# Half slices in two buffers, and GpSimd's long operations spread over the batches

### What is the reference?

```python
z = relu(einsum('bsh,bhk->bsk', hidden, Wd) + bd)      # B 16, S 512, H 512, K 128
y = hidden + einsum('bsk,bkh->bsh', z, Wu) + bu
h = (y - mu) * rsqrt(var + EPS) * g + b

def act_qdq(x):                                        # one scale for the whole tensor
    qmax = 2.0 ** (ACT_BITS - 1) - 1.0                 # 16 bits
    scale = maximum(max(abs(x)) / qmax, 1e-12)
    return clip(round(x / scale), -qmax - 1.0, qmax) * scale

def lpbq_dequant(w):                                   # 4 bits, one scale for 32 weights
    wb = w.reshape(O, I // BLOCK, BLOCK)
    s = maximum(max(abs(wb), axis=-1) / qmax, 1e-12)
    return (clip(round(wb / s), -qmax - 1.0, qmax) * s).reshape(O, I)

x1 = act_qdq(h)
up = act_qdq(x1 @ lpbq_dequant(w_up).T)                # I 1536
gate = act_qdq(x1 @ lpbq_dequant(w_gate).T)
sig = fixed_qdq_u16(sigmoid(gate))
gate = act_qdq(gate * sig)
out = x + act_qdq(gate * up) @ lpbq_dequant(w_down).T
```

### Which lines change?

- The buffers `prep` and `stage` become two sets of half the columns (HS = 768). The eight slices become sixteen halves, prepared one, two, one, one, two, one, ... in groups 12 to 23; half h is loaded in the group behind the one that prepares half h - 2, where before a slice was loaded in the group that used it.
- The gate weights' GpSimd work is at most one long operation in a batch: multiplication in batches 5, 7, 9, subtraction in 6, 8, 10. The six rounds move from batches 9 to 14 to batches 8 to 13.
- In a batch with a round VectorE adds two y tiles before it evacuates the lower halves.
- The maximum over partitions of the gate's scales moves from batch 3 to batch 2.
- The down weights of batch 2 get a place of their own and are loaded early, z of batch 1 gets another PSUM bank, some loads of the start change places, and 24 matmuls instead of 32 fill the time at the end of the adapter.

```diff
@@ -35,6 +35,8 @@
 NEG_BOUND = 0.28
 PARTS = 3
 NSG = B // 2 * NG
+HS = SL // 2
+NHS = 4 * NSL
 MARGIN = -36000.0
 
@@ -106,8 +108,9 @@
         wu_hi, wu_lo = [carve(hmem, 65536 + n * 24576, 2 * NSL * SL, F16).rearrange("p (a b) -> p a b", b=SL)
                         for n in range(2)]
         assert A0 == slot(B)
-        prep = [carve(hmem, a, SL, F32) for a in (77824, 83968, 102400)] + [carve(hmem, 108544, SL, I16)]
-        stage = [carve(hmem, 83968 + n * 3072, SL, F16) for n in range(2)]
+        prep = [[carve(hmem, a + p * 3072, HS, F32) for a in (77824, 83968, 102400)] +
+                [carve(hmem, 108544 + p * 1536, HS, I16)] for p in R2]
+        stage = [[carve(hmem, 83968 + p * 3072 + n * 1536, HS, F16) for n in range(2)] for p in R2]
 
         nat = [[carve(hmem, at + p * 8192, 2048, F32) for p in R3] for at in (slot(11), 65536)]
@@ -126,6 +129,13 @@
         nat_m, nat_s, nat_t, nat_r, nat_c = zip(small(hmem, slot(10), 1)[:3] + [carve(arena, 43008 + n * NS * 4, NS, F32) for n in R2], small(hmem, 90112, 2))
         xin = [mem3(arena, p * 8192, ST, H) for p in R4]
         wdn = [mem3(arena, 32768 + p * 2048, HK, KB) for p in R2]
+        wdn.append(wgs[:, 0, 2048:3072].bitcast(F32).rearrange("p (a b) -> p a b", a=HK))
+
+        def z_place(b):
+            return ptr + 3 if b == 1 else pz
+
+        def wd_place(b):
+            return b if b < 3 else (b - 3) % 2
         wup = [carve(arena, 36864 + p * 2048, H, F32) for p in R2]
         bup = [arena[0:PARTS, (40960 + p * 1024) // 4:(41984 + p * 1024) // 4].bitcast(BF16) for p in R2]
         zsb = [carve(hmem, p * 2048, S, F32) for p in R2]
...
@@ -232,11 +242,16 @@
         e_in, e_uq, e_oq, e_hi, e_split, e_first = pair("e_in"), sem("e_uq"), sem("e_oq"), sem("e_hi"), sem("e_split"), sem("e_first")
         e_mm, e_tile, x_in, res_ok, o_stored = sem("e_mm"), sem("e_tile"), pair("x_in"), pair("res_ok"), pair("o_stored")
-        part_at = {9: 0, 10: 1, 11: 2}
-        round_at = {9 + r: (r // 2, r % 2) for r in range(2 * NG)}
+        quant_at = {4 + 2 * p: p for p in range(NG)}
+        values_at = {5 + 2 * p: p for p in range(NG)}
+        lower_at = {6 + 2 * p: p for p in range(NG)}
+        round_at = {8 + r: (r // 2, r % 2) for r in range(2 * NG)}
         quant_dve, quant_act = (0, 2, 6, 14), (1, 3, 7, 15, 13, 5, 12, 4, 8, 9, 10, 11)
-        slice_at = {12: 0, 13: 1, 15: 2, 16: 3, 18: 4, 19: 5, 21: 6, 22: 7}
+        halves_at = {12 + 3 * n + c: h for n in range(4) for c, h in enumerate(((4 * n,), (4 * n + 1, 4 * n + 2), (4 * n + 3,)))}
+
+        def half_slice(w, h):
+            return w[:, h // 2, h % 2 * HS:(h % 2 + 1) * HS]
         maxima_at = {4: (0, 1), 5: (2,), 6: (3,), 7: (4, 5)}
         m_order = (1, 6, 2, 5, 7, 3, 4)
         m_first = (1, 2, 6, 5, 7, 3, 4)
@@ -301,7 +316,7 @@
             def load_wd(b):
                 p = profile(b)
-                sp.dma_start(wdn[b % 2], wd_dn[bass.ds(p, 1)].rearrange("a p (k n) -> p (a k) n", n=KB)).then_inc(in_z[b % 2], 16)
+                sp.dma_start(wdn[wd_place(b)], wd_dn[bass.ds(p, 1)].rearrange("a p (k n) -> p (a k) n", n=KB)).then_inc(in_z[wd_place(b)], 16)
             def load_col(b):
                 p = profile(b)
@@ -317,19 +332,25 @@
             def load_x_in(b):
                 sp.dma_start(xin[b % 4], x[b].rearrange("(t p) h -> p t h", p=P)).then_inc(in_x[b % 4], 16)
-            def load_slice(s):
-
-                if s > 0:
-                    sp.wait_ge(prep_lo, NG + s)
-                if s > NSL:
-                    for n in range(2):
-                        sp.dma_start(wdn_scr[n][:, (s - 1 - NSL) * SL:(s - NSL) * SL], stage[n]).then_inc(wdn_out, 16)
-                    sp.wait_ge(wdn_out, 32 * (s - NSL))
-                sp.dma_start(prep[0], wtr[bass.ds(s, 1)].rearrange("a p n -> p (a n)")).then_inc(prep_in, 16)
-                for dst, rows in ((prep[1], r_rows), (prep[2], s_rows)):
+            def load_half(h):
+
+                s, cs, p = h // 2, slice(h % 2 * HS, (h % 2 + 1) * HS), h % 2
+                if h >= 2:
+                    sp.wait_ge(prep_lo, NG + h - 1)
+                if h >= NHS // 2 + 2:
+                    spill_half(h - 2)
+                    sp.wait_ge(wdn_out, 32 * (h - 1 - NHS // 2))
+                sp.dma_start(prep[p][0], wtr[s][:, cs]).then_inc(prep_in[p], 16)
+                for dst, rows in ((prep[p][1], r_rows), (prep[p][2], s_rows)):
                     for q in range(4):
-                        src = rows[bass.ds(s, 1), q, :].partition_broadcast(BLK)
-                        sp.dma_start(dst[32 * q:32 * q + 32, :], src.rearrange("r a n -> r (a n)")).then_inc(prep_in, 16)
+                        sp.dma_start(dst[32 * q:32 * q + 32, :],
+                                     rows[s, q, cs].partition_broadcast(BLK)).then_inc(prep_in[p], 16)
+
+            def spill_half(h):
+
+                at = (h - NHS // 2) * HS
+                for n in range(2):
+                    sp.dma_start(wdn_scr[n][:, at:at + HS], stage[h % 2][n]).then_inc(wdn_out, 16)
             load_xT(0)
             sp.wait_ge(ids_in, 16)
@@ -337,20 +358,18 @@
             load_col(0)
             load_xT(1)
             load_wd(1)
+            load_col(1)
             sp.wait_ge(bias_ok, 1)
             sp.dma_start(b_scr, bias_part).then_inc(bias_out, 16)
             load_x_in(0)
             load_xT(2)
+            load_wd(2)
             load_y(0)
-            load_col(1)
             load_y(1)
             load_x_in(1)
-            load_blocks(0, 0, [0])
             load_col(2)
             load_x_in(2)
-            load_blocks(0, 0, [1])
-            sp.wait_ge(z_done, 1)
-            load_wd(2)
+            load_blocks(0, 0, [0, 1])
 
             for b in range(B):
@@ -397,11 +416,14 @@
                     load_blocks(1, 2, ((0,), (1, 2))[n - 6])
                 if n == 11:
                     spill_scales()
-                if n in slice_at:
-                    load_slice(slice_at[n])
+                    load_half(0)
+                    load_half(1)
+                for h in halves_at.get(n - 1, ()):
+                    load_half(h + 2)
                 if n > 0:
                     store_gate(n - 1, 0)
             store_gate(NSG - 2, 1)
+            load_half(NHS - 1)
             store_gate(NSG - 2, 0)
             for q in (2, 5):
                 sp.wait_ge(p_done[q], 2 * NSG)
...
@@ -539,11 +561,11 @@
                     last = nc.gpsimd.tensor_tensor(blocks[1], by_kt(nat[0][p], kt), blocks[0], ALU.subtract)
                 last.then_inc(prep_lo, 1)
-            def w_lower(s):
-
-                pool.wait_ge(prep_hi, NG + s + 1)
-                hi, lo = (wu_hi[:, s, :], wu_lo[:, s, :]) if s < NSL else stage
-                nc.gpsimd.tensor_tensor(lo, prep[0], hi, ALU.subtract).then_inc(prep_lo, 1)
+            def w_lower(h):
+
+                pool.wait_ge(prep_hi, NG + h + 1)
+                hi, lo = [half_slice(w, h) for w in (wu_hi, wu_lo)] if h < NHS // 2 else stage[h % 2]
+                nc.gpsimd.tensor_tensor(lo, prep[h % 2][0], hi, ALU.subtract).then_inc(prep_lo, 1)
             def rstd(b):
                 pool.wait_ge(var_ok, b + 1)
@@ -554,16 +576,16 @@
             pool.wait_ge(const_ok, 10)
             for b in range(B):
                 rstd(b)
-                if b + 2 in part_at:
-                    part_lower(part_at[b + 2])
-                if b + 3 in part_at:
-                    part_values(part_at[b + 3])
-                if b == 3:
+                if b in lower_at:
+                    part_lower(lower_at[b])
+                if b in values_at:
+                    part_values(values_at[b])
+                if b == 2:
                     all_max(smax_ok, 1, k("smax0"), k("sall0"), sall_ok)
             all_max(hm_ok, 1, k("hm"), k("hma"), hma_ok)
             all_max(smax_ok, 2, k("smax1", 2), k("sall1", 2), sall_ok)
-            for s in range(2 * NSL):
-                w_lower(s)
+            for h in range(NHS):
+                w_lower(h)
             all_max(gm_ok, 1, k("gm", 2), k("gma", 2), gma_ok)
             pool.wait_ge(flag_ok, 1)
             flag = pool.value_load(flag_sb[0:1, 0:1], min_val=0, max_val=1)
@@ -592,17 +614,17 @@
                 nc.scalar.activation(hi[:, :, 0:512], part_ps[0], ACT.Copy, scale=4.0)
                 nc.scalar.activation(hi[:, :, 512:896], part_ps[1], ACT.Copy).then_inc(part_hi_ok, 1)
-            def w_upper_u(s):
-
-                act.wait_ge(prep_w, NG + s + 1)
-                hi = wu_hi[:, s, :] if s < NSL else stage[0]
-                nc.scalar.activation(hi, prep[0], ACT.Copy).then_inc(prep_hi, 1)
+            def w_upper_u(h):
+
+                act.wait_ge(prep_w, NG + h + 1)
+                hi = half_slice(wu_hi, h) if h < NHS // 2 else stage[h % 2][0]
+                nc.scalar.activation(hi, prep[h % 2][0], ACT.Copy).then_inc(prep_hi, 1)
             def relu(b):
                 act.wait_ge(in_c[b % 4], 16 * (b // 4) + 16)
```

(71 more changed lines are left out.)

### What does the profiler show before the change?

One profiled execution on the slowest core, in us unless ns is written; L12 is line 12 of the kernel. 1 busy time (PEld: TensorE's weight loads), 2 busy tenths in 40 slices (PEclk: granted clock), 3 DMA queues, 4 the chain that ended last, 5 costly groups with the idle time before them and its releaser, 6 DMA issues.

```text
span 1747.7 us, 20197 instructions
## 1 busy us (share of the span) xinstructions
PE 1677.7 (96%) x7508; PEld 759.3 (43%) x7508; DVE 1206.4 (69%) x1409; ACT 789.8 (45%) x644; POOL 74.5 (4%) x53
## 2 busy tenths in 40 slices
PE   7988989999999898999999999999999999999999
PEld 2344444444444433444444444444444444444444
DVE  3795678898877875788888788888545345445543
ACT  1465566423332431588777787777212112112110
POOL 0033000000010100000000000000000000000000
PEclk8989999999999999999999999999999999999999
DMA  8654302543456457687777777778737546565652
GB/s 308 241 186 173 131 1 96 216 170 121 150 184 205 156 180 225 254 287 259 251 259 247 254 253 254 258 241 280 272 137 296 192 184 248 198 228 197 243 206 103
DMA packets 96811, 364.65 MB, mean 209 GB/s; under 512 B 10162, under 2 KB 10722, under 8 KB 77042
## 3 DMA queue, kind: packets, MB, share of 16 engines
q1 hardware_dynamic: 88258, 347.14, 56.7%
q10 hardware_dynamic: 8496, 16.78, 2.6%
HBM read 217.72 MB, written 146.17 MB: 208 GB/s over the span
## 4 chain that ended last, share of the span: by engine, by line
PE 70%; DVE 10%; DMA 8%; issue 5%; ACT 3%; SPq 2%; POOL 1%; DVEq 0%; POOLq 0%; ACTq 0%
PE psum L1454 9%; PE psum L1455 9%; PE psum L1453 9%; PE psum L1548 7%; PE psum L1550 7%; PE psum L1549 7%; PE psum L1497 5%; PE psum L1498 5%; PE psum L1499 5%; DMA hmem<-up_scr 4%; DMA hmem<-s_scr 4%; SPq L332 1%; PE psum L1374 1%; PE psum L1361 1%; DVE hmem L935 1%
## 5 line engine op out<-in xcount | busy, mean ns | idle before, releaser
L1454 PE MATMUL psum<-hmem 128*128 128x512 f16 x768 | 291.3, 379 | 0.0
L1455 PE MATMUL psum<-hmem 128*128 128x512 f16 x768 | 291.3, 379 | 0.0
L1453 PE MATMUL psum<-hmem 128*128 128x512 f16 x768 | 291.2, 379 | 0.0
L1548 PE MATMUL psum<-hmem 128*128 128x512 f16 x752 | 285.3, 379 | 3.0 <-DVE hmem L1302 3.0
L1550 PE MATMUL psum<-hmem 128*128 128x512 f16 x752 | 285.3, 379 | 0.0
L1549 PE MATMUL psum<-hmem 128*128 128x512 f16 x752 | 285.2, 379 | 0.0
L1497 PE MATMUL psum<-hmem,wgs 128*128 128x512 f16 x672 | 258.4, 385 | 24.5 <-DVE hmem L1078 14.1
L804 ACT ACTIVATE wgs<-hmem,K 128x2048 int16<-128x2048 f32 x48 | 96.1, 2002 | 390.9 <-DMA hmem<-up_scr 384.7
L1498 PE MATMUL psum<-hmem,wgs 128*128 128x512 f16 x672 | 258.8, 385 | 0.0
L1499 PE MATMUL psum<-hmem,wgs 128*128 128x512 f16 x672 | 258.4, 384 | 0.0
L1297 DVE SCALAR_TENSOR_TENSOR hmem<-wgs,K 128x2048 int16<-128x2048 int16 x47 | 110.4, 2349 | 89.2 <-ACT wgs L804 87.6
(11 more groups left out here) (163 smaller groups left out, 2052.7 us busy)
## 6 DMA issues: line engine op xcount, KB each, us to landing
gate_scr<-hmem SPq DMA_DIRECT2D x48, 1024.0 KB, 4.6
hmem<-gate_scr SPq DMA_DIRECT2D x48, 1024.0 KB, 7.7
hmem<-up_scr SPq DMA_DIRECT2D x48, 1024.0 KB, 7.3
up_scr<-hmem SPq DMA_DIRECT2D x47, 1024.0 KB, 4.8
hmem<-x_in SPq DMA_DIRECT2D x32, 1024.0 KB, 7.9
wgs<-g_scr SPq DMA_DIRECT2D x48, 512.0 KB, 4.8
hmem<-xT_in SPq DMA_DIRECT2D x16, 1024.0 KB, 5.5
out<-hmem ACTq DMA_DIRECT2D x15, 1024.0 KB, 5.7
```

Of the source, the lines that this page charges most:

```text
L1453: T.matmul(half[m % 2][:, o, :], hi, ah, start=(kt == 0), stop=False)
L1454: T.matmul(half[m % 2][:, o, :], hi, al, start=False, stop=False)
L1455: last = T.matmul(half[m % 2][:, o, :], lo, ah, start=False, stop=(kt == HK - 1))
L1548: T.matmul(half[u][:, t, :], ah, hi, start=first, stop=False)
```

### What were the times without the change?

| | us |
|---|---|
| median of 3 runs | 1749.47 |
| lowest and highest | 1748.03, 1753.69 |
| the profiled execution's own time | 1749.95 |
| its span in the trace | 1747.7 |
| TensorE matmuls busy | 1677.7 (96%) |
| VectorE busy | 1206.4 (69%) |
| ScalarE busy | 789.8 (45%) |
| GpSimd busy | 74.5 (4%) |

### Faster or slower?

Change in run time: -2.7%.

The changed kernel takes 1703.16 us (median of 4 runs, 1701.19 to 1704.42) against 1749.38 us for the kernel before in the same runs (1748.03 to 1753.69). The ratio is 0.9731, 95% interval 0.9711 to 0.975: 46.2 us faster.

A forecast was written before the change was run, and what follows sets the result against it. The prediction took TensorE as the limit of the gate products where nothing disturbs it. From 1749.5 us it took 28 us for the products and 16 us for the adapter, giving 1705.5, so 1706 us, range 1692 to 1726.

The forecast's parts named there:

- The products, 28 us of a loss of 32: Gate products: two buffer sets, asked about one group earlier, end VectorE's slice wait; 28 of 32 us gained.
- the early request of each half ends the wait: Gate products: asking for each half about one group of products earlier removes VectorE's wait of 49.2 us.
- The gate store held up by 18 loads and two spills: Gate products: SyncE stores late, ScalarE's copy stalls some 5 us in twelve groups, 60 us; slower, chance 0.03.
- The start, 7.5 us: Start of the adapter: loading the third down weights early ends TensorE's wait for them, gaining 7.5 us.
- The first maximum on GpSimd, 2 us lost: Adapter: the 11.6 us wait at the maximum over partitions stays and comes behind more VectorE work, 2 us lost.
- The batches with rounds, 10 us: Adapter rounds: spreading GpSimd's long operations saves 6 us; two earlier y sums save 0.7 us in each of six, 4 us.

### Why the prediction came out near, and where it was wrong

The main cause of the measured 46.2 us is VectorE's wait for slice loads in the gate products. With the half slices alone the kernel takes 1719.65 us instead of 1749.88. Before, VectorE came to each slice 4 to 9 us ahead of its data (49.2 us in all) and its sums for TensorE stood behind it, so TensorE stood idle in seven pieces of 2.3 to 5.9 us, 23.8 us in all, and ran 43 matmuls behind them at the lower clock (1.2 GHz), which cost 9.1 us more. After, the wait is 11.6 us and none of these pieces is left; the one idle piece over 1 us from 450 us on, 3.3 us, has another cause. The rest of the gain is the adapter's: with its changes alone the kernel takes 1738.46 us, 11.4 us less.

The forecast was 1706 us, by 28 us from the products and 16 us from the adapter. In what follows, a stop is VectorE's wait for a load together with its work on that load, and rstd is GpSimd's operation in each batch of the adapter. Point by point:

- **The products, 28 us of a loss of 32: right in kind, a little small.** They gained 30.8 us (474.43 to 443.63).
- **What does it: that the early request of each half ends the wait was about half of it.** With each half requested only in the group that uses it, the products lost 14.8 of the 30.8 us again; 16 stayed. A late half brings up to 6 us of wait and 1.9 us of work, and TensorE mostly had work for some 7 us when VectorE stopped. In a kernel with both halves of a slice in one place, blocks of 3.8 us without a wait cost nothing, two stops of 7.4 and 7.7 us neither, and stops of 13 us cost 4 to 5 us. The limit is not sharp: with the late halves a stop of 4.5 us, with a VectorE operation behind it that took 2.5 us instead of 1.2, cost 3.2 us. The reading is that halving shortens most stops below the limit, and that the early request takes the load, and above all the spill ahead of it, out of the stop. Whole slices with an early request were not run, so the two shares are not measured apart. The Trainium skill ("Trainium Kernel Development and Optimization", "Best Practices") says to double-buffer so that DMA overlaps with compute. The changed kernel agrees, with 11.6 us of wait instead of 49.2. The trace of the late halves shows the other side of it: with two buffers and a late request 35.0 us of wait stayed.
- **The gate store held up by 18 loads and two spills: it happened once, not twelve times.** ScalarE's copy waited 7.1 us and TensorE 3.3 us near 626 us, in the group whose loads wait for two spills on SyncE. SyncE has both spills and all 18 loads ahead of a gate store in that one pass only, not in twelve, and there the store went out at 620.8 us. This was named as the way to a slower kernel; it cost 3.3 us. (The 60 us named for it, on top of 1705.5, would end near 1766 and not near 1760.)
- **The start, 7.5 us: mis-sized, it gave 3.6.** The second rstd moved from 44.99 to 41.37 us. The early load of the third down weights took TensorE's idle of 6.27 us away, as forecast. But it went ahead of the loads for the first y, TensorE stood 4.23 us before that instead of 1.18. The matmuls of three of the four y tiles then took 2.08 us at the lower clock (1.2 GHz, granted clock 0.50 from 23 to 28 us) where they took 1.12 us before. The forecast had only looked at what waits for the weights, not at what the weights now stand in front of. The start is not steady: in the three other kernels with the same start the second rstd came 4.0, 5.9 and 8.6 us earlier than before, and in the one with 8.6, the adapter's changes alone, the idle was 2.80 us and the tiles stayed at the full clock. TensorE before and after:

```profile
18.36 0.37 PE L1373 MATMUL psum<-hmem,ones 3*128 3x512 bf16 x1 [1.18 <-issue]
...
30.18 6.70 PE L1361 MATMUL psum<-hmem 128*128 128x512 f32 x8 [6.27 <-issue]
```

```profile
19.48 0.37 PE L1398 MATMUL psum<-hmem,ones 3*128 3x512 bf16 x1 [4.23 <-issue]
...
21.68 2.08 PE L1399 MATMUL psum<-hmem 128*128 128x512 f32 x2
```

- **The first maximum on GpSimd, 2 us lost: wrong in sign, the step that failed.** The forecast that it "stays and comes behind more VectorE work" took the 11.6 us of idle for a fixed price of the operation. From VectorE's last operation to the next rstd it took 16.7 us before and 7.4 us after, and between the third and the fifth rstd the adapter gained 5.9 us, with one block maximum (2.2 us) and the second half of the scales (2.5 us) more on VectorE in between. It is not the place in the batches: moved to batch 2 with nothing packed ahead of it, it took 16.3 us, and left in batch 3 behind two block maxima, which hold up the loads as well, 7.5 us. In the long cases loads were running in the first 2 us behind VectorE's operation, in the quick ones none was; the mechanism stays open.
- **The batches with rounds, 10 us: mis-sized, 2.6.** The forecast took 14.2 us for each round batch. The last two are that (14.20 and 14.19, before 14.91). But the rounds begin in batch 8 now, while the long operations run up to batch 10, and those steps are 18.1, 16.5, 18.1 and 16.6 us. The trace shows ScalarE as the limit in the step of 18.1 us into batch 10: norm to 152.6 us, then two upper halves of the gate weights (1.9 us), relu, and only then the evacuation of the round at 154.97. What was moved away from GpSimd's queue met the rounds on ScalarE's. This is read from the trace; no run tested it alone. ScalarE's timeline after (start us, us, operation, idle before; line 634 is norm, 608 the upper halves of the weights, 627 relu, 614 the evacuation):

```profile
149.67 2.93 ACT L634 ACTIVATE hmem<-hmem 128x512 f32<-128x512 f32 x4 [5.41 <-DVE hmem L983]
152.50 1.99 ACT L608 ACTIVATE wgs<-hmem 128x1024 f16<-128x1024 f32 x2
154.40 0.67 ACT L627 ACTIVATE hmem<-psum,hmem 128x512 f32<-128x512 f32 x1
154.97 1.00 ACT L614 ACTIVATE wgs<-psum 128x1024 f16<-128x1024 f32 x1
```

The adapter's three terms measured 3.6, 5.9 and 2.6 us, in sum 12.1 against 16, while the products gave 2.8 more than forecast and the stages behind them 2.2. So the total came within 3 us with three of its terms off, because their errors cancelled; that nearness is luck. The 12.1 us are of one trace: in the three others with the same adapter it ended 12.5, 15.5 and 16.7 us earlier than before, and most of that spread is in the start.

### What carries over to other kernels?

Count how long the bound engine can live when its supplier stops, and hold each stop of the supplier (wait and work together) below that. Here what was well below cost nothing in most cases, so a block of work need not be cut for its own sake. A second buffer pays more when the request is moved as well: look at what stands ahead of it in the issuing program, a spill with its wait above all. And when a load is put forward, look at the loads that it now passes.

### What did the runs show of the hardware?

The first maximum over partitions on GpSimd is either quick or slow, and nothing lies in between. The gap below runs from the end of VectorE's last operation for it to the next operation on GpSimd. The next two columns give the DMA share, which is the busy share of the core's 16 DMA engines.

| kernel | batch | gap, us | DMA share, first 2 us | DMA share, whole gap |
|---|---|---|---|---|
| before | 3 | 16.7 | 0.93 | 0.58 |
| half slices alone | 3 | 16.5 | 1.00 | 0.59 |
| maximum moved to batch 2 | 2 | 16.3 | 0.81 | 0.55 |
| changed kernel | 2 | 7.4 | 0.00 | 0.39 |
| adapter's changes alone | 2 | 8.5 | 0.00 | 0.45 |
| changed, halves requested late | 2 | 7.8 | 0.00 | 0.57 |
| changed, both halves in one group | 2 | 8.5 | 0.00 | 0.48 |
| two block maxima packed ahead of it | 3 | 7.5 | 0.00 | 0.53 |

VectorE's last operation for it and the next one on GpSimd, first in the kernel before, then in the changed kernel:

```profile
70.20 0.35 DVE L871 TENSOR_REDUCE K<-hmem 128x1 f32<-128x192 f32 x1
87.29 1.05 POOL L551 TENSOR_TENSOR hmem<-hmem 128x4 f32<-128x4 f32 x1 [11.56 <-issue]
```

```profile
60.42 0.35 DVE L893 TENSOR_REDUCE K<-hmem 128x1 f32<-128x192 f32 x1
68.20 1.05 POOL L573 TENSOR_TENSOR hmem<-hmem 128x4 f32<-128x4 f32 x1 [6.70 <-issue]
```

So the amount of loading beside it does not tell the two apart (0.57 with 7.8 us, 0.58 with 16.7 us), but whether loads are running when it begins does, in eight kernels of eight. The second maximum in the changed kernel is quick: VectorE's operation ahead of it starts at 234.06 us and the one behind it at 234.79.

```profile
234.06 0.17 DVE L1023 TENSOR_REDUCE K<-hmax 128x1 f32<-128x19 f32 x1
234.79 0.15 DVE L1025 TENSOR_SCALAR K<-K 128x1 f32<-128x1 f32 x1 [0.55 <-POOL K L545]
```

The Trainium skill ("GPSIMD Engine Reference", "2.1 Instruction dispatch") says that the first call of a freshly loaded kernel on GpSimd costs about 6 us more for loading its code. By that rule, with the 0.7 us of the second maximum, an estimate of the gap is about 7 us, and the five quick cases, 7.4 to 8.5 us, come near it. In the three slow cases the measured gap is more than twice that, and the measurement decides. That the running loads delay the fetch of the code is a reading that fits all eight kernels. It is not shown: the fetch itself is not seen in the traces, and VectorE's and the other engines' work beside it differed too, so how the delay comes about stays open.
